# Sigmoid attention with its context loaded in 6 KB pieces a period ahead, and its output product as three f16 products

## The chip, the cores and the metric

The kernel runs on one core of one Trainium2 chip. The metric is the device time of one execution in microseconds (us), taken as the median over several runs. One further execution was recorded by the hardware profiler; the rows shown here are from it.

## The reference, cut to what matters

The program is a stack of four layers on a batch of 32 samples. Each layer adds a cross-attention to `x` (32 x 56 x 128) and then a feed-forward part with experts. All attentions read the same context `ctx` (32 x 1500 x 128, f32). The change touches the attention of the first layer, which has a sigmoid in place of the softmax, and the way in which the context rows lie in memory, which the third layer's attention reads as well.

```
q      = LN(x) @ Wq.T + bq                      # 56 x 64 for one sample
k      = ctx @ Wk.T + bk                        # 1500 x 64
alpha  = sigmoid(q k^T / sqrt(128)) * keep      # 56 x 1500; keep drops the keys that the mask rules out
x      = x + alpha @ ctx                        # 56 x 128
```

The kernel multiplies `q` by `Wk` first, so the score product runs over the 128 context features.

## The kernel before

The whole program keeps `x` on the chip as `xT` (128 features x 1792 columns, 32 samples of 56). It is a chain of phases. Each phase is a block in which every engine runs its own list of instructions, ordered only by semaphores; between phases all engines meet. The order of the phases is: layer norm, sigmoid attention (`sigmoid_attention`, lines 185 to 389), experts; query-softmax attention "a1", experts; key-softmax attention "a2" (`key_softmax_attention`, lines 962 to 1412, called with `proj=None`), experts; a third softmax attention, experts.

**Loops.** `over_pairs` (line 52) writes the step for the first pairs of samples out, then makes a hardware loop over the middle pairs, then writes the last pair out. The sigmoid attention has two pairs written out ahead of the loop and one behind it, so 13 turns of the loop of two samples each; a2 has one ahead, 14 turns and one behind. The code of one output product stands 8 times in TensorE's list of the sigmoid phase. `reach(eng, sem, k, per, off)` (line 41) makes an engine wait until semaphore `sem` has counted `per*k + off`.

**Sigmoid attention, one sample n (two buffers of everything, index n mod 2).** Its 1500 keys are 12 tiles of 125.

- SyncE (lines 233 to 239) loads `ctxT[n+2]` (128 partitions of 6000 bytes) when the scores of n are done, and then the context rows `cx[n+1]` (125 partitions, each 12 rows of 512 bytes which lie 64,000 bytes apart in memory) when the output product of n-1 is done. Both kinds of load, and later loads of the phase, are issued on one queue in this order.
- TensorE, at step n: 12 transposes of the sigmoids of n-1 (line 266); three score products of n with 500 columns (line 275); one transpose of the output of n-2 (`turn`, line 283); the output product of n-1, 12 f32 matmuls of 128 columns that accumulate in one bank (line 292). An f32 matmul stands as two MATMUL records in the trace.
- ScalarE: the sigmoid of n over 56 x 1500 (line 331), then the copy of the output of n-1 out of PSUM (`leave`, line 325).
- VectorE: `mask` (line 369) multiplies the transposed sigmoids of n-1 by `keep` into `alpha` (125 x 672); `pick` (lines 359 and 360) takes the queries of n+1; `add` (line 377) adds the output of n-2 to `xT`.

Ahead of the first sample SyncE loads the weights, `ctxT[0]`, the mask, `ctxT[1]` and `cx[0]` (lines 222 to 229). VectorE waits for the mask, makes `keep` (line 346) and only then copies the queries out of PSUM (line 349). The order of work is written out by hand; no planner is in it.

**Key-softmax attention a2.** TensorE works on tiles of 128 query rows, 7 for a sample: nine f16 matmuls of 500 columns (line 1142), 12 transposes (line 1155), 36 f16 matmuls of 128 columns (line 1173) and a transpose (line 1184). GpSimd splits the context rows, loaded with the same 512-byte pieces as above (line 1063), into two f16 parts (lines 1096 and 1099). TensorE's first score waits for the queries of sample 0, which come back from memory (`qx_in[0]`).

Of the kernel before, what the change touches and what calls it, by code (L numbers as in the profile page):

```python
# [14 lines left out]
F16 = mybir.dt.float16  # L15
# [3 lines left out]
ALU = mybir.AluOpType  # L19
# [50 lines left out]
def samples(k):  # L70

    for j in range(2):
        yield j, isinstance(k, int) and k == 0 and j == 0, isinstance(k, int) and k == NPAIR - 1 and j == 1
# [111 lines left out]
def sigmoid_attention(ph, xT, xnT, ctxT_d, ctx_d, mask_d, wqT_d, bq_d, wk_d, bk_d, ident, psum, ahead=()):  # L185

# [3 lines left out]
    with ExitStack() as ctx:  # L194
# [9 lines left out]

        sig = [sb(f"sig{i}", [D, LK]) for i in range(2)]
        alpha = [sb(f"alpha{i}", [KT, NT, LQ]) for i in range(2)]
        y = [sb(f"y{i}", [D, D]) for i in range(2)]
        weights_in, mask_in, keep_done, cleared = sem("weights_in"), sem("mask_in"), sem("keep_done"), sem("cleared")
        q_ready, q_done, qk_ready, qk_done, qb_ready, qb_done = map(
# [10 lines left out]
        @block.sync  # L220
        def _(sp):
            sp.dma_start(wqT[:], wqT_d).then_inc(weights_in, 16)
            sp.dma_start(wk[:], wk_d).then_inc(weights_in, 16)
            sp.dma_start(bq[:], bq_d).then_inc(weights_in, 16)
            sp.dma_start(bk[:], bk_d).then_inc(weights_in, 16)
            sp.dma_start(ctxT[0][:], ctxT_d[0]).then_inc(ctxT_in[0], 16)
            sp.dma_start(masked[:], mask_d).then_inc(mask_in, 16)
            sp.dma_start(ctxT[1][:], ctxT_d[1]).then_inc(ctxT_in[1], 16)
            sp.dma_start(cx[0][:], ctx_d[0]).then_inc(cx_in[0], 16)

            def step(k):
                for j, _, last in samples(k):
                    if not (isinstance(k, int) and k == NPAIR - 1):
                        reach(sp, s_ready, k, 2, j + 1)
                        sp.dma_start(ctxT[j][:], ctxT_d[2 * k + j + 2]).then_inc(ctxT_in[j], 16)
                    if not last:
                        reach(sp, o_ready, k, 2, j)
                        sp.dma_start(cx[1 - j][:], ctx_d[2 * k + j + 1]).then_inc(cx_in[1 - j], 16)
            over_pairs(sp, step, PEELED)
            for to, source, loaded in ahead:  # L240
                sp.dma_start(to, source).then_inc(loaded, 16)

        @block.tensor
        def _(pe):
# [40 lines left out]
            def output(k, j):  # L285

                i = 1 - j
                reach(pe, alpha_done, k, 2, j)
                pe.wait_ge(cx_in[i], (k + j) * 16)
                reach(pe, y_done, k, 2, j - 1)  # L290
                for t in range(NT):
                    last = nc.tensor.matmul(psum[0:LQ, O_BANK, 0:D], alpha[i][:, t, :], cx[i][:, t, :],
                                            start=t == 0, stop=t == NT - 1)
                last.then_inc(o_ready, 1)

            def step(k):
# [14 lines left out]
        @block.scalar  # L311
        def _(act):
            for c in range(NCH):
                act.wait_ge(q_ready, c + 1)
                nc.scalar.activation(qT[:, c * CH:(c + 1) * CH], psum[0:DK, c, 0:CH], ACT.Identity,
                                     bias=bq[:]).then_inc(q_done, 1)

            act.wait_ge(cleared, 4)

            def leave(k, j):  # L320

                i = 1 - j
                reach(act, o_ready, k, 2, j)
                reach(act, yT_ready, k, 2, j - 2)
                nc.scalar.activation(y[i][0:LQ, :], psum[0:LQ, O_BANK, 0:D], ACT.Copy).then_inc(y_done, 1)

            def step(k):
                for j, first, _ in samples(k):
                    reach(act, s_ready, k, 2, j + 1)
                    reach(act, sigT_ready, k, 2, j - 1)  # L330
                    nc.scalar.activation(
                        sig[j][0:LQ, :].rearrange("q (a n) -> q a n", a=3), psum[0:LQ, S_BANKS, 0:500],
                        ACT.Sigmoid, bias=bias[j][:], scale=SCALE).then_inc(sig_done, 1)
                    if not first:
                        leave(k, j)
            over_pairs(act, step, PEELED)
            leave(NPAIR, 0)

        @block.vector
        def _(dve):  # L340
# [2 lines left out]
                nc.vector.memset(sig[i][:], 0.0).then_inc(cleared, 1)  # L343
            dve.wait_ge(mask_in, 16)

            nc.vector.tensor_scalar(keep[:], masked[:], 1.0, None, ALU.not_equal).then_inc(keep_done, 1)
            for c in range(NCH):
                dve.wait_ge(qk_ready, c + 1)
                nc.vector.tensor_copy(qkT[:, c * CH:(c + 1) * CH], psum[:, 4 + c, 0:CH]).then_inc(qk_done, 1)
# [12 lines left out]
            def mask(k, j):  # L362

                i = 1 - j
                b = 2 * k + j - 1
                reach(dve, sigT_ready, k, 2, j)
                reach(dve, o_ready, k, 2, j - 2)
                split = lambda x: x.rearrange("p (a t) q -> p a t q", a=3)
                nc.vector.tensor_tensor(
                    split(alpha[i][:]), psum[0:KT, T_BANKS, :].rearrange("p a (t q) -> p a t q", t=4)[:, :, :, 0:LQ],  # L370
                    split(keep[:, b, :].unsqueeze(2).broadcast_to([KT, NT, LQ])), ALU.mult).then_inc(alpha_done, 1)

            def add(k, j):

# [6 lines left out]
            def step(k):  # L381
                for j, first, last in samples(k):
                    if not first:
                        mask(k, j)
                    if not last:
                        reach(dve, s_ready, k, 2, j)
                        reach(dve, sig_done, k, 2, j)
                        pick(*((k, 1) if j == 0 else (k + 1, 0)))
                    if not (isinstance(k, int) and k == 0):
                        add(k, j)  # L390
# [568 lines left out]
    return pieces  # L959


def key_softmax_attention(ph, name, xnT, ctxT_d, ctx_d, source, dest, query_weights, proj, scale, ident, ones, masks, psum):

# [11 lines left out]
    with ExitStack() as ctx:  # L977
# [142 lines left out]
        def _(pe):  # L1120
# [106 lines left out]
            def step(k):  # L1227
                for j, first, last_sample in samples(k):
                    for r in range(RT):
                        s = RT * j + r  # L1230
                        if r == 0:
# [3 lines left out]
                            else:  # L1235
# [2 lines left out]
                        scores(k, j, r, s)  # L1238
                        rest(k, j, r, s, not (first and r < 1), not (first and r < 2), not (first and r < 3),
                             not last_sample, proj and not first)  # L1240
            over_pairs(pe, step)
            for s in range(3):
                rest(NPAIR, -1, s, s, s < 1, s < 2, True, False, False)
# [1702 lines left out]
def build(nc, a, out):  # L2946

    with ExitStack() as ctx:
# [44 lines left out]
        norm("n0")  # L2993
        with ExitStack() as kept:
            held = ExpertWeights(nc, kept, ctx, "e0", 128, 3, 352, a["L0_ffn_w1"], a["L0_ffn_w3"], a["L0_ffn_w2"], None)
            sigmoid_attention(ph, xT, xnT, a["ctxT"], a["ctx"].rearrange("b (t p) d -> b p t d", p=KT),
                              a["mask"], a["L0_xattn_WqT"], col("L0_xattn_bq"), a["L0_xattn_Wk"], col("L0_xattn_bk"), ident,
                              psum, ahead=held.loads())
            held.pairs(kept)
# [23 lines left out]
        with nc.sbuf_tensor("w_out2", [D, H, D], F32) as w_out:  # L3023
            with nc.sbuf_tensor("w_in2", [D, H, D], F32) as w_in:
                with ExitStack() as held:
# [4 lines left out]
                                for n, to in zip(names, weights)])  # L3030
                    folded_weights(ph, weights, weights_in, a["L2_xattn_gate"].rearrange("(o d) -> o d", o=1), bo[1],
                                   w_in, w_out, psum)
                key_softmax_attention(ph, "a2", xnT, a["ctxT"], a["ctx"].rearrange("b (t p) d -> b p t d", p=KT),
                                      qx2_d, ox_d, w_in, None, 64.0 ** -0.5, ident, ones, None, psum)
            output_projection(ph, "o2", xT, ox_d, w_out, bo[1], psum)
        norm("n5")
        experts(ph, "e2", xT, xnT, None, a["L2_ffn_w_gateT"], a["L2_ffn_w_upT"], a["L2_ffn_w_downT"], None,
# [89 lines left out]
```

## Time and profile before

| | us |
|---|---|
| median of 3 runs | 4190.12 |
| lowest and highest run | 4185.22, 4194.77 |
| the profiled execution's own time | 4192.19 |
| its span, first to last instruction | 4190.3 |

The span is less than the execution's time by 1.9 us. TensorE is busy for 3734.1 us of the span, VectorE for 2728.3, ScalarE for 2271.2 and GpSimd for 1566.2. In the views, PE is TensorE's matmul side and PEld its weight loads, DVE is VectorE, ACT is ScalarE, POOL is GpSimd and SP is SyncE; a "q" behind a name is that engine's sequencer. Times of a view count from the start of the span. The sigmoid attention lies at about 29 to 396 us, a2's samples at about 1753 to 2972 us.

### The profile page before, as it was taken

To read this page: it belongs to the slowest core of one execution; us is meant where nothing else is said; L and a number is where in the kernel's file an instruction comes from. 1 tells how busy PE (TensorE), PEld (TensorE's weight loads), DVE (VectorE), ACT (ScalarE), POOL (GpSimd) and SP (SyncE) were. 2 spreads that over 40 slices of the span, in tenths; PEclk is the share of its full clock that TensorE was granted. 3 is DMA by queue.
4 is the path that set the end of the run, shared out by engine and by line. 5 is a ranking of instruction groups with operands and counts; after the bars stand their busy time and mean duration, and the time that the engine had idled before them with its cause. 6 is when DMAs were issued, how large, how long until landed. Compare 5 with 4: busy or idle time off the path is not lost. (4 is left out here: it accounts for less than half of the span.)

```text
span 4190.3 us, 102801 instructions
## 1 busy us (share of the span) xinstructions
PE 3734.1 (89%) x35756; PEld 2596.3 (62%) x35756; DVE 2728.3 (65%) x5149; ACT 2271.2 (54%) x4737; POOL 1566.2 (37%) x1063
## 2 busy tenths in 40 slices
PE   6776669999999587899999999999869999999868
PEld 3554546666666365588888888888525555555546
DVE  2111528888888743688888888888266667777653
ACT  2112337777777343466666666666235666666623
POOL 0001527777777442232333332332022333333234
PEclk9888889999999798899999999999978999999979
DMA  4444133333333112522112111211322222222302
GB/s 123 138 140 129 49 94 100 94 91 99 96 89 92 61 31 53 194 68 71 59 63 70 66 65 56 70 66 37 150 56 73 69 78 73 73 73 73 103 25 57
DMA packets 224026, 342.39 MB, mean 82 GB/s; under 512 B 26207, under 2 KB 157020, under 8 KB 223102
## 3 DMA queue, kind: packets, MB, share of 16 engines
q1 hardware_dynamic: 211582, 323.73, 26.3%
q0 software_dynamic: 6720, 13.78, 1.3%
q10 hardware_dynamic: 5568, 2.75, 0.3%
q8 instruction: 104, 1.70, 0.2%
q14 instruction: 52, 0.43, 0.0%
HBM read 210.11 MB, written 40.83 MB: 60 GB/s over the span
## 5 line engine op out<-in xcount | busy, mean ns | idle before, releaser
L1274 ACT ACTIVATE a_pThi<-psum 125x512 f16<-125x512 f32 x672 | 380.6, 601 | 430.9 <-PE psum L1155 430.9
L1840 DVE TENSOR_REDUCE a_tops<-psum 112x2 f32<-112x1000 f32 x384 | 444.0, 1195 | 173.5 <-PE psum L1607 173.5
L1376 DVE TENSOR_REDUCE a_tops<-psum 128x1 f32<-128x500 f32 x672 | 435.9, 678 | 100.1 <-PE psum L1142 100.1
L935 DVE TENSOR_REDUCE a_ntop<-psum 125x16 bf16<-125x896 f32 x384 | 417.2, 1086 | 127.0 <-PE psum L745 120.3
L880 POOL TENSOR_TENSOR a_f<-a_p 125x896 f32<-125x896 f32 x192 | 400.6, 2086 | 212.9 <-ACT a_p L824 212.5
L1173 PE MATMUL psum<-a_vhi,a_pThi 125*128 125x128 f16 x2688 | 474.1, 219 | 0.4 <-DVE a_a L1357 0.4
L1173 PE MATMUL psum<-a_vhi,a_pTlo 125*128 125x128 f16 x2688 | 472.6, 219 | 0.0
L1173 PE MATMUL psum<-a_vlo,a_pThi 125*128 125x128 f16 x2688 | 472.2, 219 | 0.0
L1736 ACT ACTIVATE a_p<-psum 125x448 f32<-125x448 f32 x768 | 375.7, 541 | 164.1 <-PE psum L1644 159.5
L1142 PE MATMUL psum<-a_cThi,a_qx 128*128 128x500 f16 x1344 | 431.8, 376 | 18.5 <-issue 14.8
L824 ACT ACTIVATE a_p<-psum 125x448 f32<-125x448 f32 x768 | 375.5, 541 | 122.2 <-PE psum L753 117.6
L1325 DVE TENSOR_TENSOR a_pTlo<-psum,a_pThi 125x512 f16<-125x512 f32 x672 | 422.5, 684 | 1.9 <-ACT a_pThi L1274 0.4
L1290 ACT ACTIVATE a_p<-psum,a_shift 128x1000 f32<-128x1000 f32 x448 | 393.4, 893 | 19.1 <-DVE a_shift L1386 19.1
L1155 PE MATMUL psum<-ident,a_p 128*125 128x128 f32 x2688 | 379.1, 277 | 0.0
L1155 PEld LDWEIGHTS psum<-ident,a_p 128*125 128x125 f32 x2688 | 346.8, 188 | 30.7 <-issue 0.3
L1090 POOL TENSOR_TENSOR a_cThi<-a_ctxT,ones 128x1500 f16<-128x1500 f32 x32 | 86.0, 2686 | 630.5 <-PE psum L1142 560.3
L1772 POOL TENSOR_TENSOR a_khi<-a_k,ones 128x500 f16<-128x500 f32 x96 | 97.9, 1020 | 518.7 <-ACT a_k L1714 518.7
L1173 PEld LDWEIGHTS psum<-a_vlo,a_pThi 125*128 125x128 f16 x2688 | 263.2, 98 | 5.1
L1173 PEld LDWEIGHTS psum<-a_vhi,a_pThi 125*128 125x128 f16 x2688 | 262.2, 98 | 0.6 <-issue 0.6
L1173 PEld LDWEIGHTS psum<-a_vhi,a_pTlo 125*128 125x128 f16 x2688 | 261.9, 97 | 0.0
L1142 PE MATMUL psum<-a_cTlo,a_qx 128*128 128x500 f16 x672 | 252.1, 375 | 0.0
L763 PE MATMUL psum<-a_p,a_vz 125*32 125x224 f32 x3072 | 224.3, 364 | 7.3 <-DVE a_vz L907 3.2
(368 smaller groups left out, 8124.9 us busy)
## 6 DMA issues: line engine op xcount, KB each, us to landing
a_ctxT<-in_ctxT SPq DMA_DIRECT2D x96, 750.0 KB, 4.4
a_ks<-a_khi SPq DMA_DIRECT2D x512, 93.8 KB, 2.1
a_ks<-a_klo SPq DMA_DIRECT2D x384, 93.8 KB, 2.1
sa_ctxT<-in_ctxT SPq DMA_DIRECT2D x32, 750.0 KB, 15.3
sa_cx<-in_ctx SPq DMA_DIRECT2D x32, 750.0 KB
a_cx<-in_ctx SPq DMA_DIRECT2D x32, 750.0 KB
qx_scratch<-a_stage SPq DMA_DIRECT2D x4, 3584.0 KB, 10.8
a_qx<-qx_scratch SPq DMA_DIRECT2D x32, 448.0 KB, 3.4
```

The lines of the kernel that those rows point to most:

```text
L824: nc.scalar.activation(p[:, s % RING, 8 * a:8 * a + 8, :].rearrange("p h q -> p (h q)"), psum[0:KT, 2 * (s % 2) + a, 0:HALF], ACT.Exp, sca ...
L880: nc.gpsimd.tensor_tensor(f28[u % 2][:], pt[:, :, 0:28], pt[:, :, 28:56], ALU.add).then_inc(half_done, 1)
L935: nc.vector.tensor_reduce(ntop[s % 2][:].rearrange("p (a h) -> p a h", a=2), psum[0:KT, 2 * (s % 2):2 * (s % 2) + 2, 0:HALF].rearrange("p ...
L1142: last = nc.tensor.matmul(psum[:, m, 0:500], qx[j][:, q, r * 128:(r + 1) * 128], cT[j][c][:, keys], start=n == 0, stop=n == 2)
L1155: last = nc.tensor.transpose(psum[0:KT, T_BANK + i, m * D:(m + 1) * D], p[s % 2][:, t * KT:(t + 1) * KT], ident[:])
L1173: last = nc.tensor.matmul(psum[:, O_BANK, 0:c.stop - c.start], pT[s % 2][x][:, t, :], vs[j][y][:, t, c], start=t == 0 and n == 0, stop=t = ...
L1274: nc.scalar.activation(pT[s % 2][0][:, 4 * i:4 * i + 4, :].rearrange("p t n -> p (t n)"), psum[0:KT, T_BANK + i, :], ACT.Copy).then_inc(hi ...
L1290: nc.scalar.activation(p[s % 2][:].rearrange("p (a n) -> p a n", a=3)[:, at:to, :], psum[:, at:to, 0:500], ACT.Exp, bias=shift[:, s:s + 1] ...
L1325: nc.vector.tensor_tensor(pT[s % 2][1][:, t, :], psum[0:KT, T_BANK + i, :].rearrange("p (t n) -> p t n", t=4), pT[s % 2][0][:, t, :], ALU. ...
L1376: nc.vector.tensor_reduce(tops[:, s, m:m + 1], psum[:, m, 0:500], AX.X, ALU.max).then_inc(tops_done, 1)
L1736: nc.scalar.activation(p[s % NP][:, 2 * a:2 * a + 2, :].rearrange("p g n -> p (g n)"), bank(n)[0:KT, 0:HALVES], ACT.Exp, scale=scale).then ...
L1840: nc.vector.tensor_reduce(tops[0:QTOP, 2 * half:2 * half + 2, i, m], psum[0:QTOP, pair_at(n):pair_at(n) + 2, 0:500], AX.X, ALU.max).then_i ...
```

## The change

Three things are changed. The context rows are laid out in memory so that the 12 rows of one partition lie side by side: a load is then 125 pieces of 6144 bytes. They are loaded two samples ahead, as soon as VectorE has read the old ones. The output product of the sigmoid attention runs in f16: both `alpha` and the context rows are split into a leading f16 part and the f16 rest, and three products (leading x leading, leading x rest, rest x leading) replace the f32 one. The leading parts are made by ScalarE, the rests by VectorE. `keep` carries a factor 2^14, which the copy out of PSUM takes off again. In a2, TensorE gets 130 waits for `qx_in[0]` ahead of its first pair of samples.

```diff
@@ sigmoid_attention
+    POWER = 2.0 ** 14
+        a16 = [[sb(f"a16{i}{x}", [KT, NT, LQ], F16) for x in ("hi", "lo")] for i in range(2)]
+        c16 = [[sb(f"c16{i}{x}", [KT, NT, D], F16) for x in ("hi", "lo")] for i in range(2)]
+        a_hi, a_lo, c_hi, c_lo = sem("a_hi"), sem("a_lo"), sem("c_hi"), sem("c_lo")
@@ SyncE
             sp.dma_start(ctxT[0][:], ctxT_d[0]).then_inc(ctxT_in[0], 16)
+            sp.dma_start(cx[0][:], ctx_d[0]).then_inc(cx_in[0], 16)
             sp.dma_start(masked[:], mask_d).then_inc(mask_in, 16)
             sp.dma_start(ctxT[1][:], ctxT_d[1]).then_inc(ctxT_in[1], 16)
-            sp.dma_start(cx[0][:], ctx_d[0]).then_inc(cx_in[0], 16)
+            sp.dma_start(cx[1][:], ctx_d[1]).then_inc(cx_in[1], 16)
...
                     if not (isinstance(k, int) and k == NPAIR - 1):
                         reach(sp, s_ready, k, 2, j + 1)
                         sp.dma_start(ctxT[j][:], ctxT_d[2 * k + j + 2]).then_inc(ctxT_in[j], 16)
-                    if not last:
-                        reach(sp, o_ready, k, 2, j)
-                        sp.dma_start(cx[1 - j][:], ctx_d[2 * k + j + 1]).then_inc(cx_in[1 - j], 16)
+                        reach(sp, c_lo, k, 2, j + 1)
+                        sp.dma_start(cx[j][:], ctx_d[2 * k + j + 2]).then_inc(cx_in[j], 16)
@@ TensorE, output
-                reach(pe, alpha_done, k, 2, j)
-                pe.wait_ge(cx_in[i], (k + j) * 16)
+                reach(pe, a_lo, k, 2, j)
+                reach(pe, c_lo, k, 2, j)
                 reach(pe, y_done, k, 2, j - 1)
                 for t in range(NT):
-                    last = nc.tensor.matmul(psum[0:LQ, O_BANK, 0:D], alpha[i][:, t, :], cx[i][:, t, :],
-                                            start=t == 0, stop=t == NT - 1)
+                    for x, (of, c) in enumerate(((0, 0), (0, 1), (1, 0))):
+                        last = nc.tensor.matmul(psum[0:LQ, O_BANK, 0:D], a16[i][of][:, t, :], c16[i][c][:, t, :],
+                                                start=t == 0 and x == 0, stop=t == NT - 1 and x == 2)
@@ ScalarE
-                nc.scalar.activation(y[i][0:LQ, :], psum[0:LQ, O_BANK, 0:D], ACT.Copy).then_inc(y_done, 1)
+                nc.scalar.activation(y[i][0:LQ, :], psum[0:LQ, O_BANK, 0:D], ACT.Copy,
+                                     scale=1.0 / POWER).then_inc(y_done, 1)
+            def leading(k, j):
+                i = 1 - j
+                reach(act, alpha_done, k, 2, j)
+                reach(act, o_ready, k, 2, j - 2)
+                nc.scalar.activation(a16[i][0][:], alpha[i][:], ACT.Copy).then_inc(a_hi, 1)
             def step(k):
                 for j, first, _ in samples(k):
+                    act.wait_ge(cx_in[j], (k + 1) * 16)
+                    reach(act, o_ready, k, 2, j - 1)
+                    nc.scalar.activation(c16[j][0][:], cx[j][:], ACT.Copy).then_inc(c_hi, 1)
+                    if not first:
+                        leading(k, j)
                     reach(act, s_ready, k, 2, j + 1)
...
@@ VectorE
-            nc.vector.tensor_scalar(keep[:], masked[:], 1.0, None, ALU.not_equal).then_inc(keep_done, 1)
+            nc.vector.tensor_scalar(keep[:], masked[:], 1.0, POWER, ALU.not_equal, ALU.mult).then_inc(keep_done, 1)
@@ mask
                 reach(dve, sigT_ready, k, 2, j)
-                reach(dve, o_ready, k, 2, j - 2)
...
+                reach(dve, a_hi, k, 2, j)
+                reach(dve, o_ready, k, 2, j - 2)
+                nc.vector.tensor_tensor(a16[i][1][:], alpha[i][:], a16[i][0][:], ALU.subtract).then_inc(a_lo, 1)
@@ step, between mask and pick
+                    reach(dve, c_hi, k, 2, j + 1)
+                    reach(dve, o_ready, k, 2, j - 1)
+                    nc.vector.tensor_tensor(c16[j][1][:], cx[j][:], c16[j][0][:], ALU.subtract).then_inc(c_lo, 1)
@@ key_softmax_attention, TensorE, ahead of over_pairs; called with lead=130 in a2
+            for _ in range(lead):
+                pe.wait_ge(qx_in[0], 16)
@@ build and kernel: both attentions take a["ctx"] as it is, and the host lays it out as
-        "ctx": i["ctx_1024"]        (read as "b (t p) d -> b p t d")
+        "ctx": i["ctx_1024"].reshape(B, NT, KT, D).transpose(0, 2, 1, 3)
```

## Rows read from the trace of the kernel before

**Rows 1.** Windows, sigmoid loop: stretch; busy us (records) by engine; clock; DMA share; GB/s.

```profile
93.70:359.00 265.30, 199.57 (x1035) 140.27 (x1034) 29.26 (x96) 42.61 (x48) 0.00 (x0) 0.88 0.46 140
```

**Rows 2.** Waits of TensorE: who waited for what, us in total, times, longest.

```profile
PE psum L292 <- issue: 52.8, 15, 5.4
...
PE psum L292 <- DMA sa_cx<-in_ctx: 27.3, 13, 3.4
```

**Rows 3.** Timeline of TensorE, sigmoid phase: start, us, line, tiles, records [idle before].

```profile
236.19 2.83 PE L292 MATMUL psum<-sa_cx,sa_alpha 125*56 125x128 f32 x24 [0.60 <-DMA sa_cx<-in_ctx]
238.94 1.57 PE L266 MATMUL psum<-ident,sa_sig 128*125 128x128 f32 x12
240.45 2.72 PE L275 MATMUL psum<-sa_ctxT,sa_qk 128*56 128x500 f32 x6
243.10 0.33 PE L283 MATMUL psum<-ident,sa_y 128*128 128x128 f32 x1
247.91 4.47 PE L292 MATMUL psum<-sa_cx,sa_alpha 125*56 125x128 f32 x24 [4.48 <-issue]
```

**Rows 4.** Timeline of SyncE's DMA issues in the same stretch.

```profile
243.84 0.29 SPq L238 DMA_DIRECT2D sa_cx<-in_ctx  x1
244.32 10.36 SPq L235 DMA_DIRECT2D sa_ctxT<-in_ctxT  x1
```

**Rows 5.** The sigmoids: records, ns min/median/max, first and last start in us.

```profile
L331 ACT ACTIVATE sa_sig<-psum,sa_bias x32: 1505/1505/1507, 52.1 to 379.0; 56x1500 f32<-56x1500 f32 x32
```

**Rows 6.** DMA, 1796 to 1801 us: only context rows; packets, then queue's packets, MB, share.

```profile
DMA packets 1042, 0.54 MB, mean 108 GB/s; under 512 B 0, under 2 KB 1041, under 8 KB 1041
...
q1 hardware_dynamic: 1041, 0.53, 35.5%
```

**Rows 7.** DMA, 1743 to 1746 us: only packets of 3584 bytes.

```profile
DMA packets 352, 1.26 MB, mean 421 GB/s; under 512 B 0, under 2 KB 0, under 8 KB 352
...
q1 hardware_dynamic: 352, 1.26, 102.7%
```

**Rows 8.** DMA issues of the page: KB each, median us from issue to landing.

```profile
a_ctxT<-in_ctxT SPq DMA_DIRECT2D x96, 750.0 KB, 4.4
```

**Rows 9.** ScalarE by form: splits from SBUF; busy us, mean ns of one.

```profile
L2497 ACT ACTIVATE e_up_hi<-e_in 128x1024 f16<-128x1024 f32 x4 | 3.9, 1040 | 0.0
L2497 ACT ACTIVATE e_up_hi<-e_in 128x816 f16<-128x816 f32 x4 | 3.2, 867 | 0.0
```

**Rows 10.** VectorE by form: the rests of splits.

```profile
L2504 DVE TENSOR_TENSOR e_down_lo<-e_down,e_down_hi 128x1024 f16<-128x1024 f32 x4 | 8.9, 2274 | 0.0
...
L2908 DVE TENSOR_TENSOR e_hid1lo<-e_hid,e_hid1hi 128x512 f16<-128x512 f32 x12 | 8.2, 685 | 0.0
...
L2908 DVE TENSOR_TENSOR e_hid1lo<-e_hid,e_hid1hi 128x384 f16<-128x384 f32 x12 | 6.6, 552 | 0.0
```

**Rows 11.** Timeline of TensorE in a2: first and last of 24 f16 matmuls.

```profile
1768.76 0.22 PE L1173 MATMUL psum<-a_vhi,a_pThi 125*128 125x128 f16 x1
...
1770.04 0.22 PE L1173 MATMUL psum<-a_vhi,a_pTlo 125*128 125x128 f16 x1
```

**Rows 12.** Timeline, VectorE ahead of the first sample: mask, query copies, first pick.

```profile
38.25 0.36 DVE L346 TENSOR_SCALAR sa_keep<-sa_masked 125x384 f32<-125x384 int32 x1 [5.70 <-DMA sa_masked<-in_mask]
...
38.81 2.88 DVE L349 COPY sa_qkT<-psum 128x448 f32<-128x448 f32 x4 [0.20 <-PE psum L251]
...
45.42 0.19 DVE L359 COPY sa_qk<-sa_qkT 128x56 f32<-128x56 f32 x1
```

**Rows 13.** Timeline: the last add of the sigmoid phase.

```profile
395.28 0.21 DVE L377 TENSOR_TENSOR xT<-xT,psum 128x56 f32<-128x56 f32 x1 [10.63 <-PE psum L283]
```

**Rows 14.** TensorE's sequencer, waits that stand alone: ns min/median/max, first and last start.

```profile
L46 PEldq EVENT_SEMAPHORE  x220: 51/51/19422, 45.7 to 3951.8; - x110
```

**Rows 15.** DMA queue that carries instructions in large packets, 1830 to 1905 us.

```profile
q8 instruction: 6, 0.10, 0.6%
```

**Rows 16.** All DMA packets by size, 1905 to 2885 us.

```profile
DMA packets 50317, 63.64 MB, mean 65 GB/s; under 512 B 1378, under 2 KB 40378, under 8 KB 50316
```

More of the change, by code:

```diff
@@ L226, in _ @@
             sp.dma_start(ctxT[0][:], ctxT_d[0]).then_inc(ctxT_in[0], 16)
+            sp.dma_start(cx[0][:], ctx_d[0]).then_inc(cx_in[0], 16)
             sp.dma_start(masked[:], mask_d).then_inc(mask_in, 16)
             sp.dma_start(ctxT[1][:], ctxT_d[1]).then_inc(ctxT_in[1], 16)
-            sp.dma_start(cx[0][:], ctx_d[0]).then_inc(cx_in[0], 16)
+            sp.dma_start(cx[1][:], ctx_d[1]).then_inc(cx_in[1], 16)
             def step(k):
-                for j, _, last in samples(k):
+                for j, _, _ in samples(k):
                     if not (isinstance(k, int) and k == NPAIR - 1):
@@ L336, in _ @@
             over_pairs(act, step, PEELED)
+            leading(NPAIR, 0)
             leave(NPAIR, 0)
@@ L959, in row_pieces, with key_softmax_attention @@
     return pieces
-def key_softmax_attention(ph, name, xnT, ctxT_d, ctx_d, source, dest, query_weights, proj, scale, ident, ones, masks, psum):
+def key_softmax_attention(ph, name, xnT, ctxT_d, ctx_d, source, dest, query_weights, proj, scale, ident, ones, masks, psum, lead=0):
     nc = ph.nc
@@ L2995, in build @@
             held = ExpertWeights(nc, kept, ctx, "e0", 128, 3, 352, a["L0_ffn_w1"], a["L0_ffn_w3"], a["L0_ffn_w2"], None)
-            sigmoid_attention(ph, xT, xnT, a["ctxT"], a["ctx"].rearrange("b (t p) d -> b p t d", p=KT),
+            sigmoid_attention(ph, xT, xnT, a["ctxT"], a["ctx"],
                               a["mask"], a["L0_xattn_WqT"], col("L0_xattn_bq"), a["L0_xattn_Wk"], col("L0_xattn_bk"), ident,
@@ L3032, in build @@
                                    w_in, w_out, psum)
-                key_softmax_attention(ph, "a2", xnT, a["ctxT"], a["ctx"].rearrange("b (t p) d -> b p t d", p=KT),
-                                      qx2_d, ox_d, w_in, None, 64.0 ** -0.5, ident, ones, None, psum)
+                key_softmax_attention(ph, "a2", xnT, a["ctxT"], a["ctx"],
+                                      qx2_d, ox_d, w_in, None, 64.0 ** -0.5, ident, ones, None, psum, lead=130)
             output_projection(ph, "o2", xT, ox_d, w_out, bo[1], psum)
@@ L3083 @@
     a = {
-        "xT": i["x"].reshape(T, D).T, "ctx": i["ctx_1024"], "ctxT": i["ctx_1024"].transpose(0, 2, 1),
+        "xT": i["x"].reshape(T, D).T, "ctx": i["ctx_1024"].reshape(B, NT, KT, D).transpose(0, 2, 1, 3),
+        "ctxT": i["ctx_1024"].transpose(0, 2, 1),
         "mask": i["mask_BxS2_ik1"].reshape(B, NT, KT).transpose(2, 0, 1),
```

## The prediction

> **What bounds the kernel now.** I read the sigmoid phase alone, since two of the three edits lie in it: first its windows, then TensorE's waits and timeline, then SyncE's issues, last the DMA packets. In the loop, 24 samples take 265.3 us, 11.05 us each; TensorE is busy for 199.6 of them, VectorE for 29.3, ScalarE for 42.6 [rows 1]. No engine is full. TensorE's idle time stands in front of the output product: 27.3 us end with the context rows, 52.8 us are put down to "issue" [rows 2]. I read these as the same wait, because the two kinds alternate in front of the same line: 0.60 us for one sample, 4.48 us for the next [rows 3]. The second product then takes 4.47 us where the first took 2.83: after an idle stretch it runs in part at the lower clock level, and the loop's granted clock is 0.88 on average [rows 1, 3].
>
> Behind the wait is the DMA. SyncE issues `cx`, then needs 10.36 us to get the next `ctxT` issued [rows 4]: the descriptors of the pieces ahead of it fill the queue. Where only context rows move, 108 GB/s flow, and engines for 35.5% of 16 are busy, that is 5.7 at 19 GB/s each [rows 6]. Where large packets move on all engines it is 421 GB/s, 26.3 an engine [rows 7]. So 768,000 bytes of `cx` take 7.1 us, and as many of `ctxT` 1.8 us: 8.9 us a sample on the engines that carry both, and 11.05 with what the mixture of small and large packets loses (2.1 us). The phase is bound by the load of the context rows in 512-byte pieces.
>
> The Trainium skill ("DMA: Bandwidth & Descriptors", section "Why a DMA increments its semaphore by 16 and not by 1") says that such a load is spread over the largest number up to 16 that divides the outer dimension: for 125 partitions 5 engines. By that rule, the trace agrees (5.7 with overlap), and 6 KB pieces stay on 5 engines.
>
> **The change, part by part.**
>
> *Pieces of 6 KB.* I take the engine count as it is and the rate of the large packets: 5 x 26.3 = 131 GB/s, 5.85 us for `cx`. With `ctxT` (1.8 us on every engine) this is 7.7 us a sample. The ends: if the loss by mixing stays whole, 9.8 us; if the load spread over all 16 engines, 3.6 us, and something else would bound. I take 0.2 us of loss, since both kinds are then large: a period of 7.9 us.
>
> *Loads a period ahead.* `cx[n+2]` is issued when its rests are made. From the landing of `cx[n]` to that point: leading part of 1536 columns on ScalarE, 0.83 ns a column from the two forms, 1.04 + 0.43 = 1.47 us [rows 9]; the leading part of `alpha`, which ScalarE takes next, 672 columns, 0.87 - 0.12 = 0.75 us; on VectorE 1.04 ns a column and 0.15 us fixed, so 0.85 us for the rest of `alpha` and 1.75 us for that of the context rows [rows 10]. Sum 4.8 us. An issue lands after 4.4 us, of which 1.8 are transfer [rows 8], so 2.6 us are fixed: 7.4 us until the next load is in full flow, in which the DMA works off the other buffer's `cx` and `ctxT` (7.7 us). It just fits. Upper end: the 1024-column row of VectorE costs 2.27 us, 2.2 ns a column [rows 10]; the rest of the rows is then 3.4 us and the chain 9.1. Once the chain is longer than 7.7 us, two periods are the chain and one transfer: (9.1 + 7.7) / 2 = 8.4 us. I take the lower price, the one of the two forms that agree with each other. SyncE's issue of `ctxT` no longer stands behind 1500 pieces; `cx` is now queued behind VectorE's last subtraction, and behind it only the next `ctxT`, which is not due for a period.
>
> *The product.* 12 f32 matmuls in 2.83 us at full clock become 36 f16 ones; 24 start within 1.28 us, 0.0557 us apart [rows 11], so 2.0 us, 0.8 us less; at the lower clock level twice that, 4.0 us, against the 4.47 us of the product behind a wait. TensorE's work at full clock is 2.0 + 1.57 + 2.72 + 0.33 = 6.6 us as shown, and a little less without the overlapping ends [rows 3]. It is below 7.9, so the product's own gain is worth nothing in the loop while the load lasts longer: the load hides it. Without that cover TensorE would be the bound at about 6.5.
>
> *Splits.* They add 2.2 us to ScalarE's 1.8 us a sample and 2.6 us to VectorE's 1.2 (rows 1, divided by 24). Both stay at 4 us of 7.9. They lie ahead of the product: transposes, mask, leading part, rest take 1.6 us from mask to rest more than before, while TensorE does the scores (2.72) and `turn`. In ScalarE's list the leading part of the context waits for its load, and behind it stand the leading part of `alpha`, the sigmoid and the copy out; so the product of n-1 waits for the load of n. At a load-bound period that costs no more than the load does.
>
> *The phase summed.* First to last sigmoid: 326.9 us now [rows 5], 31 x 7.9 = 244.9 then: -82.0. From the last sigmoid's start to the end of the last add now 395.5 - 379.0 = 16.5 us [rows 13], with the last product behind a late load; then sigmoid 1.5, transposes 1.6, mask 0.9, leading 0.75, rest 0.85, product 2.0, copy, turn and add 0.8, handovers 0.4: 8.8, so -7.7. Ahead of the first sample the mask is queued behind `cx[0]`: 5.85 us later, `keep` at 44.1 instead of 38.25, then 0.36 + 2.88 us of VectorE and 0.3 for the small scaling, first pick at 47.6 instead of 45.42 [rows 12]: +2.2. Nothing here hides it.
>
> *The 130 waits in a2.* All but the first are run when the queries of sample 0 have landed, and the first score follows: nothing covers them. A wait that stands alone takes 51 ns at least [rows 14]; 130 x 0.051 = 6.6 us. Below: 0, if they overlapped; above 13, at twice as much. I take 6.6, the row's own value.
>
> *Code places.* The output product stands 8 times in TensorE's list and grows by 24 instructions each, so all later loops lie 192 further on, a2's 322. In the first turn of a2's loop 6 code packets came [rows 15]; in the 980 us after it no packet of that size [rows 16]: the loop stays resident. I cost this at nothing, because a2 stays resident where it lies now and a loop's length is not changed by either edit; the price if the new place does not hold it is a rival. The Trainium skill ("Runtime: NRT & Kernel Launch", "Instruction fetch mechanics") gives TensorE 2048 instructions in blocks of 256, and a branch out of the window a fetch.
>
> *a2's rows.* GpSimd gets them sooner; TensorE has no gap in a2 that a load ends. Nothing.
>
> Sum: -82.0 - 7.7 + 2.2 + 6.6 = -80.9 us. The profiled execution took 4192.2 us, so 4111.3; from the median of 4190.1 it is 4109.
>
> **The rivals.**
>
> *A, the load leaves the way.* If 6 KB pieces use all 16 engines, the DMA needs 3.6 us and TensorE bounds at 6.5: 31 x 6.5 = 201.5, -125.4 instead of -82.0, so 4066. For it: no row shows 6 KB pieces on 125 partitions. Against: 5.7 busy engines now.
>
> *B, the pieces bring nothing.* The context rows stay at 7.1 us and the mixing loss goes: 8.9 us a sample, 31 x 8.9 = 275.9, -51.0, so 4140. For it: 512-byte packets are whole packets already. Against: 19 GB/s an engine in rows 6, 26.3 in rows 7. The Trainium skill ("DMA: Bandwidth & Descriptors", "Specifications") has 512 bytes as enough for line rate; by that rule B would hold, and the two rows speak against it.
>
> *C, a2's loop no longer stays resident.* Each of its 14 turns, after the first, then waits at the branch for code: 13 x 3 us, taking most of a DMA's 4.4 us to landing [rows 8] for one fetch, 39 us on top: 4148. For it: 6 packets in one turn are already much of a resident loop, and the place moves by 322. Against: nothing in rows 16 stalls now.
>
> *D, slower.* ScalarE's list turns the two buffers into one chain: load, leading part, product, rest, next load, with no load under way meanwhile. Fixed 2.6, transfers 7.7 and 4.8 us of splits make 15.1 us in place of 7.9, which with 10.55 now [rows 5] is 31 x 4.55 = +141, 4332; it turns to a loss once the chain between a landing and the next flow, 7.4 us above, passes about 13.3: (13.3 + 7.7) / 2 = 10.5. Below that the other buffer hides it. For it: one late step holds three others. Against: the loads alternate over two buffers, and 7.4 is far from 13.
>
> **How the numbers follow.** Forecast 0.60, with a range of its own of 4098 to 4128 (periods of 7.6 to 8.4, waits up to 13 us); A 0.11; B 0.15; C 0.08; D 0.04; 0.02 for a sum near zero. About 8 us is what a measurement tells from no change (0.2%). All cases but D and the last are faster: 0.94, same 0.02, slower 0.04. The range takes B and C in and leaves out A and D: 4082 to 4150.
>
> **What would show it.** Right: sigmoids about 7.9 us apart; DMA at about 195 GB/s through the loop; SyncE's `ctxT` issues well under 1 us; the product in about 2 us; `keep` at 44; the first score of a2 some 7 us further behind the landing of its queries; no code packets in a2's loop after its first turn. Wrong: a period under 7 (A) or at 9 (B); packets of code in every turn of a2 (C); TensorE waiting for the leading part of `alpha` with the DMA idle (D).

## The result and the profile after

The changed kernel takes 4148.4 us (median of 5 runs, 4142.0 to 4162.1), the kernel before, beside it, 4185.3 us (5 runs). The ratio is 0.9915, with a 95% interval from 0.9887 to 0.9942: faster by 0.85%, some 37 us, where the prediction had 4109 us and 81 us less. The profiled execution took 4147.7 us (span 4145.9) against 4192.2 (span 4190.3), so 44.4 us are to be found in the traces.

The sigmoids of the kernel after, which answer to [rows 5], and one of its last additions, which answers to [rows 13] (operation, records, ns min/median/max, first and last start in us; then a timeline row: start, us, line):

```profile
L351 ACT ACTIVATE sa_sig<-psum,sa_bias x32: 1487/1491/1507, 51.5 to 332.2; 56x1500 f32<-56x1500 f32 x32
...
344.05 0.21 DVE L400 TENSOR_TENSOR xT<-xT,psum 128x56 f32<-128x56 f32 x1 [2.85 <-PE psum L289]
```

Three numbers follow. The period is (332.2 - 51.5) / 31 = 9.06 us (10.55 before; 7.9 forecast). It is a mean over all 31 gaps, the first and last of which differ: before, the first four are near 7.2 us and the later ones near 11.0; after, they are near 9.1 from the third on and 11 to 12 for the last two. The first sigmoid starts 0.6 us earlier. From the last sigmoid to the end of the last addition it is 344.26 - 332.17 = 12.1 us (16.5 before). The phase therefore ends at 344.3 instead of 395.5: 51.2 us gained. TensorE's wait ahead of a2's first score gives back the 130 waits, 21.7 us of "issue" where 14.8 stood before, +6.9. That makes -44.3 of the -44.4 us. That the rest comes to nothing is in part chance: the first score product of a1 comes 51.3 us earlier than before and its last 49.4, the first of a2 40.8 (6.9 of it are the waits) and the first of the third attention 44.3, so shifts of 2 to 3 us between the phases cancel.

What TensorE waits for now, against [rows 2], from 93.7 to 359 us (waiting line, tile waited for and its maker; us in total, times, longest):

```profile
PE psum L299 <- DVE sa_a161lo L394: 30.2, 14, 4.3
PE psum L299 <- DVE sa_a160lo L394: 25.6, 13, 2.7
```

It no longer waits for the rows themselves but for the rest of `alpha`. That is only the last link. On VectorE that rest waits for its leading part, and ScalarE makes the leading part behind the leading part of the context, which waits for the load. One period of ScalarE, and SyncE's issues in it:

```profile
207.61 1.48 ACT L346 ACTIVATE sa_c160hi<-sa_cx 125x1536 f16<-125x1536 f32 x1 [3.52 <-DMA sa_cx<-in_ctx]
209.00 0.74 ACT L340 ACTIVATE sa_a161hi<-sa_alpha 125x672 f16<-125x672 f32 x1
...
203.22 0.27 SPq L244 DMA_DIRECT2D sa_cx<-in_ctx  x1
208.11 0.36 SPq L242 DMA_DIRECT2D sa_ctxT<-in_ctxT  x1
212.42 0.27 SPq L244 DMA_DIRECT2D sa_cx<-in_ctx  x1
```

The prices of the splits are as forecast (1.48 and 0.75 us, on VectorE 0.86 and 1.75). From the start of the context's leading part at 207.61 to the next issue of `cx` at 212.42 are the 4.8 us of the prediction, and an issue of `ctxT` takes 0.36 us. What the prediction did not have is in the DMA. Two windows of the same period (stretch, us; busy us and records of PE, PEld, DVE, ACT, POOL; clock; DMA share; GB/s):

```profile
204.00:208.00 4.00, 4.00 (x19) 1.93 (x17) 0.86 (x1) 0.47 (x2) 0.00 (x0) 1.00 0.32 132
209.00:212.00 3.00, 1.22 (x12) 1.22 (x13) 2.13 (x2) 2.14 (x3) 0.00 (x0) 0.79 1.01 248
```

From 204 to 208 only the five engines that carry the rows are busy (a share of 0.32 is 5 of 16), at 132 GB/s, the 26.3 GB/s an engine that the prediction took. Of the packets that start there 53 are rows and 34 are these engines' own part of the last burst of `ctxT`; they take 237 and 230 ns on average. From 209 to 212 the next burst is in flight beside the rows. All 16 engines count as busy, yet 248 GB/s flow; [rows 7] had 421 GB/s at the same share. In the packet records from 100 to 250 us half of the 6000-byte packets take over 300 ns (a quarter take 229 or less), and the 6144-byte ones take 292 ns on average instead of 234. The five engines need 25 x 0.234 + 8 x 0.229 = 7.7 us a sample for their packets at full rate; the period is 9.06. I call the 1.36 us between them the mixing loss; the forecast had 0.2.

The packet records say where it is. From 100 to 240 us a row packet that overlaps a packet of the burst takes 315 ns on average, any other 243. Over the 25 of a sample that is 1.43 us beyond 234 ns each for those that overlap and 0.07 for the rest. Fewer than five packets are in flight for 0.3% of that time, so the five engines always have work.

My theory after this: the five engines that carry the rows bound the phase, splits and product bound nothing, and the missing 36 us are this loss. The rivals: the new chain through ScalarE and VectorE sets 9.06, or TensorE does.

### The profile page after: what moved, and what is told of

Read it like the earlier page. It is cut to its first block and busy times, and to the rows that moved or that the text cites. A ratio compares the mean times of both kernels' runs of the same rounds, so it can differ in the third digit from the quotient of the medians.

```text
span 4145.9 us, 103869 instructions
## 1 busy us (share of the span) xinstructions
PE 3701.9 (89%) x36140; PEld 2566.7 (62%) x36140; DVE 2805.6 (68%) x5213; ACT 2339.1 (56%) x4801; POOL 1567.3 (38%) x1063
## 3 DMA queue, kind: packets, MB, share of 16 engines
q8 instruction: 105, 1.72, 0.2%
## 5 line engine op out<-in xcount | busy, mean ns | idle before, releaser
L1168 PE MATMUL psum<-a_cThi,a_qx 128*128 128x500 f16 x1344 | 431.8, 376 | 25.5 <-issue 21.7
```

The costliest lines, as they stand in the source:

```text
L1168: last = nc.tensor.matmul(psum[:, m, 0:500], qx[j][:, q, r * 128:(r + 1) * 128], cT[j][c][:, keys], start=n == 0, stop=n == 2)
```

## The experiments

All in the profile's terms: P is the period of the sigmoids.

**1. The layout alone.** The kernel before, with only

```
-  a["ctx"].rearrange("b (t p) d -> b p t d", p=KT)        (both calls)
+  a["ctx"]
-  "ctx": i["ctx_1024"]
+  "ctx": i["ctx_1024"].reshape(B, NT, KT, D).transpose(0, 2, 1, 3)
```

> The kernel before with one thing of the change: the context rows lie so that each partition is one piece of 6 KB. Loads are issued where they were, the output product is f32, no waits are added in the a2 loop. Theory (mixing): in both kernels the five DMA engines that carry the context rows set the period of the sigmoid phase, and what they lose while the context's burst crosses them (1.36 us a sample in the kernel after) is the term I took at 0.2. The pieces alone take the 8.93 us of packets per sample to 7.7, so with the loss the period comes out at 8.8 to 9.3 us (before 10.55, after 9.06), and the program at 4192 - 31 x 1.5 = about 4145 in its profile, median 4132 to 4145: faster than the kernel after, since neither 6.9 us of waits nor the head is paid. Rival (order): the issue of the rows only after the product of the sample before leaves the engines idle, and only loads a period ahead cure that: period 9.6 to 10.3, time 4155 to 4178. Rival (product): with the rows there in time the f32 product and what hangs on it set the period: also near 9.6 to 10, but then TensorE waits for no DMA.

Measured: 4138.1 us (4125.2 to 4142.1), ratio 0.9865 [0.9836, 0.9893], at least as good as the whole change. P = (322.8 - 52.7) / 31 = 8.71:

```profile
L331 ACT ACTIVATE sa_sig<-psum,sa_bias x32: 1505/1505/1507, 52.7 to 322.8; 56x1500 f32<-56x1500 f32 x32
```

That is just under the forecast of 8.8. The mixing loss here is 1.0 us; the row packets that overlap the burst take 0.97 us a sample beyond full rate. The layout by itself brings the whole gain, and the rest of the change costs: 0.35 us a sample and the waits.

**2. The f32 product kept.** The kernel after, but the rows are copied in f32 to free the load's buffer, and nothing is split:

```
-  nc.scalar.activation(c16[j][0][:], cx[j][:], ACT.Copy)
+  nc.scalar.activation(c32[j][:], cx[j][:], ACT.Copy)
-  for x, (of, c) in enumerate(((0, 0), (0, 1), (1, 0))): ... a16, c16
+  nc.tensor.matmul(..., alpha[i][:, t, :], c32[i][:, t, :], start=t == 0, stop=t == NT - 1)
-  reach(sp, c_lo, k, 2, j + 1)      ... lead=130
+  reach(sp, c_hi, k, 2, j + 1)      ... lead=0
```

> The kernel after without the splits and without the f16 product: ScalarE copies the loaded rows whole into a second f32 buffer (one instruction of 1.5 us, where the leading half was taken), which frees the load's buffer a period ahead as in the change; VectorE subtracts nothing; the product is one f32 product of 12 matmuls. The 130 waits are left out too, since TensorE's code is as long as before. Theory (mixing): the product is not on the path that sets the period: 9.0 to 9.2 us as in the kernel after (9.06), and the time is 4148 less 6.9 for the waits and 1 to 2 for a shorter tail: 4137 to 4143. Rival (TensorE is a part of the bound): the f32 product costs 0.9 to 1.2 us more a sample and the period is 9.8 to 10.2, time 4165 to 4180.

Measured: 4137.0 us (4136.9 to 4141.6), ratio 0.9876 [0.9851, 0.9901]; P = (337.0 - 51.3) / 31 = 9.22. So with the f16 product and its splits the period is 0.16 us shorter while the load bounds, 5 us in all, less than the 6.9 us that their longer code costs in waits. How much of the 0.16 is the product isn't shown, since `cx` is also freed at another point: here fewer than five packets are in flight for 4.7% of the time from 100 to 240 us (0.43 us a sample), which the kernel after does not have. What ScalarE waits for from 93.7 to 300 us says who bounds:

```profile
ACT sa_c L337 <- DMA sa_cx<-in_ctx: 136.6, 22, 9.9
```

**3. The rows on 16 engines.** The kernel after, each load of rows in the sigmoid phase in two issues:

```
-  sp.dma_start(cx[j][:], ctx_d[n]).then_inc(cx_in[j], 16)
+  sp.dma_start(cx[j][0:112], ctx_d[n][0:112]).then_inc(cx_in[j], 16)
+  sp.dma_start(cx[j][112:KT], ctx_d[n][112:KT]).then_inc(cx_in[j], 16)
-  act.wait_ge(cx_in[j], (k + 1) * 16)
+  act.wait_ge(cx_in[j], (k + 1) * 32)
```

> The kernel after, each load of context rows in two issues in the sigmoid phase: 112 partitions and 13 partitions, which should lie on 16 engines (seven partitions each) and on 13 (one each) instead of on 5 engines (25 partitions each). Theory (mixing on five engines): the bound goes; 768 KB + 768 KB at the 420 GB/s that the rows of both kernels show for loads on all engines is 3.7 us a sample, less than what the computing engines need, so the period falls to 6.5 to 7.3 us and the time to 4148 - 31 x (1.8 to 2.6) = 4067 to 4092. Rival (the computing engines' chain, ScalarE's order C_hi, A_hi, sigmoid, copy, sets 9.06): the period stays above 8.7, the time above 4137. Rival (all 16 engines share a limit of 200 to 300 GB/s when two loads flow together): 1536 KB at 300 GB/s is 5.1 us, at 200 it is 7.7: period up to 8, time up to 4115.

Measured: 4068.4 us (4067.6 to 4071.2), ratio 0.971 [0.9686, 0.9734]; P = (253.4 - 50.4) / 31 = 6.55. The window of the loop from 93.7 to 240 us, of the kernel after and then of this one:

```profile
93.70:240.00 146.30, 114.77 (x893) 76.92 (x891) 59.83 (x100) 61.06 (x64) 0.00 (x0) 0.93 0.58 172
```

```profile
93.70:240.00 146.30, 146.10 (x1215) 93.76 (x1213) 81.07 (x134) 88.06 (x89) 0.00 (x0) 1.00 0.76 233
```

TensorE goes from 78% busy at a clock of 0.93 to 99.9% at 1.00. The rival in which the chain through the splits sets 9.06 is dead: the same chain runs at 6.55. The prediction's case A had the mechanism and the number (6.5 us, 4066), only not in the changed kernel. The Trainium skill ("DMA: Bandwidth & Descriptors", section "Why a DMA increments its semaphore by 16 and not by 1") gives a load as many engines as the largest divisor up to 16 of its outer dimension: 5 for 125 partitions, 16 for 112. By that rule, the traces agree: a DMA share of 0.31, 5 of 16, where only rows flow on undivided loads (run 5), and in this run 0.845 between 205 and 206 us, when only rows move.

**4. No waits ahead of a2.** The kernel after with lead=0 instead of lead=130.

> The kernel after without the 130 waits ahead of the a2 loop. Theory (code place): the loop's code then lies so that it isn't held whole, and is fetched again in every turn; the case C of the prediction: 13 turns with some 3 us each = 39 us more, and 6.9 us less for the waits: time 4175 to 4185. q8's packets then run through the whole loop (some 6 to 7 per turn). Rival: the place of the code makes no difference, the waits are a cost alone: 4141.

Measured: 4251.9 us (4246.3 to 4262.7), ratio 1.0152 [1.0122, 1.0182]. From a2's first score to the last sample's, 1315.1 us instead of 1205.5 (1205.7 before). The queue that carries instructions (queue, packets, MB, share), from 1905 to 2885 us, first without the waits, then in the kernel after:

```profile
q8 instruction: 105, 1.72, 0.8%
```

```profile
q8 instruction: 3, 0.05, 0.0%
```

The mechanism of case C is real, and the 130 waits are what averts it. The price was sized too low, at 3 us a turn: it is 109.6 us over 14 turns, 7.8 a turn. Of the window's 980 us TensorE idles for 63.2 (24 waits of "issue" ahead of a score), and its granted clock there is 0.95 instead of 1.00, so the waits are the larger part of the price; that the lower clock is the rest is likely, not shown. In the kernel after a turn has some 1,620 matmuls and weight loads by the window's records, and a packet of code is 16 KB (1.72 MB in 105). That the 130 waits work by moving the loop's start relative to where such packets begin is argued, not shown; run 8 bears on it.

**5. and 6. The burst taken away, and halved.** The kernel after, with this in the loop (run 5 also drops the waits that belong to the load; both leave work out):

```
run 5  -  sp.dma_start(ctxT[j][:], ctxT_d[2 * k + j + 2])
run 6  -  sp.dma_start(ctxT[j][:], ctxT_d[2 * k + j + 2])
       +  sp.dma_start(ctxT[j][:, 0:750], ctxT_d[2 * k + j + 2][:, 0:750])
```

> The kernel after with the transposed context loaded only for the first two samples; the later samples score against those stale two (work left out). Only the context rows flow, on their five engines. Theory (mixing): with no burst crossing them the rows need 25 packets of 234 ns = 5.85 us a sample, so the period falls by more than the burst's own 8 x 0.229 = 1.8 us: from 9.06 to 6.5 to 6.8, which is what the computing engines need (6.55 in the run with the rows on 16 engines). Rival (no loss by mixing; the rows' own issue and landing set 9.06): only the 1.8 us go, 7.2 us.

> The kernel after with only half of each transposed context (columns 0 to 749) reloaded in the loop, the other half stale (work left out): pieces of 3000 bytes, half as many bytes. Packets alone: 25 x 0.234 + 8 x some 0.12 = 6.8 us. Theory (the loss is in proportion to the time in which the two loads flow together): 0.7 us on top, 7.3 to 7.6. Rival (a fixed loss with each burst): 1.36 on top, 8.0 to 8.3. Rival (no loss): 6.8 to 6.9.

Measured, with no burst and with half of it:

```profile
L349 ACT ACTIVATE sa_sig<-psum,sa_bias x32: 1492/1506/1507, 52.0 to 259.9; 56x1500 f32<-56x1500 f32 x32
```

```profile
L351 ACT ACTIVATE sa_sig<-psum,sa_bias x32: 1488/1506/1507, 52.6 to 284.7; 56x1500 f32<-56x1500 f32 x32
```

P = 6.71 and 7.49 (4077.0 and 4104.7 us, one run each). With half a burst the packets alone need 6.8 us and the loss is 0.7; with a whole one it is 1.36. The packet records agree: row packets that overlap the burst cost 0.64 us a sample beyond full rate with half of it and 1.43 with the whole. So between these two sizes the loss goes about with the burst's bytes. With no burst 2.35 us go, more than the 1.8 of the burst's own packets, so some of the loss went with it. This is the term that the prediction had at 0.2.

Run 5 doesn't carry the line down to zero. Its window, in the terms of those above:

```profile
93.70:240.00 146.30, 145.30 (x1218) 94.11 (x1217) 80.48 (x132) 87.57 (x90) 0.00 (x0) 1.00 0.31 116
```

TensorE is busy for 145.3 of 146.3 us, and the five engines count as busy all the time too, at 116 GB/s instead of 131: a row packet takes 260 ns on average, 6.5 us for 25, not 5.85. ScalarE still waits for the rows at each sample, 18.1 us in all. The slow packets are the first of each load (up to 1.2 us). An estimate by the prediction's own formula, the chain of 7.4 us and a transfer of 5.85 over two periods, gives 6.6 us, so that here the next load may come too late to follow the last without a gap; no run tests that. (P is 6.71 by a last gap of 10.0 us; from the fifth to the 29th sigmoid it is 6.64, and 6.59 in run 3.)

**7. 16 engines without splits.** Run 1 with each load of rows in two issues as in run 3; old order, f32 product, no waits.

> The kernel before with the rows in pieces of 6 KB and each load in two issues (112 and 13 partitions, 16 engines), loads in the old order, f32 product, no splits, no waits ahead of a2. With the load out of the way TensorE sets the period, and the run shows what the f16 product is worth there. Theory: the f32 product costs 12 x some 0.24 = 2.9 us at full clock against some 2.0 of the f16 product, so the period is 7.3 to 7.7 against 6.55, and the time 4192 - 31 x (2.85 to 3.25) = 4091 to 4104. Rival (old load order starves TensorE even on 16 engines): 8 or more, 4110 or more. Rival (the splits cost as much as the f16 product saves): 6.5 to 6.8, time 4065 to 4076, below the split version by the waits.

Measured: 4081.3 us (4068.4 to 4085.5), ratio 0.9731 [0.9714, 0.9747]; P = (276.3 - 54.0) / 31 = 7.17, TensorE busy throughout at full clock:

```profile
93.70:240.00 146.30, 146.30 (x871) 97.03 (x870) 25.42 (x83) 35.52 (x40) 0.00 (x0) 1.00 0.71 215
```

The period is a little under the forecast of 7.3, and the time 10 us under its range. So with the load out of the way the f16 product is worth 7.17 - 6.55 = 0.62 us a sample, 19 us, near the 0.8 us that the prediction worked out for it at full clock. Most of it is hidden in the changed kernel (0.16 at most show in run 2).

**8. and 10. A version that beats both.** Run 3 with lead=64; in run 8 also the mask's load ahead of the first rows.

> The kernel with the rows on 16 engines, with 64 waits ahead of a2 instead of 130 and the mask loaded ahead of the first context rows. Theory (code place): the loop's code is held whole with 64 waits too, since only the distance to a block's end counts; the waits cost 64 x 0.053 = 3.4 us instead of 6.9, and the mask some 0.5 to 1.5 us earlier lets the first scores begin up to 1 us earlier: 4068.4 - 3.5 - 0.5 = 4064, 0.1% less. Rival (130 were needed): q8 carries packets in each turn as in the run without waits, and the time is 4150 or more.

> The kernel with the rows on 16 engines with 64 waits instead of 130, the mask behind the first rows as in the kernel after. By the profiles of the two runs before, the earlier mask brought the selection of the keys forward by 2.8 us but the first sigmoid back by 1.1 us (50.4 to 51.5). If that is the mask's doing, this version ends 1 us earlier than the one with the mask ahead: 4061; if it is chance, they are equal. The 64 waits show as a first a2 product 3.5 us earlier after its wait (18.1 to 18.3 us of issue idle against 21.7).

Measured: 4062.3 us (4061.9 to 4064.0), ratio 0.9696 [0.9683, 0.9709], and without the mask's move 4064.4 us (4056.1 to 4064.9), ratio 0.969 [0.9674, 0.9706]. Two halves of an expectation. The waits: a2's first score stands behind 18.1 us of "issue" in both, 3.6 less than the 21.7 of the kernel after, and a2's scores take 1205.6 us from first to last start: the loop is as fast with 64 waits as with 130. The mask: no difference. The first sigmoid at 51.5 and 51.9 us, against 50.4 in run 3, was neither its doing nor undone without it; I had read an explanation into scatter of 1 us at the head. Both are 2% under the changed kernel.

**9. The rows issued late.** The kernel after with SyncE's old order (splits and f16 product stay):

```
-  sp.dma_start(cx[1][:], ctx_d[1])      (ahead of the loop)
...
-  reach(sp, c_lo, k, 2, j + 1)
-  sp.dma_start(cx[j][:], ctx_d[2 * k + j + 2])
+  reach(sp, o_ready, k, 2, j)
+  sp.dma_start(cx[1 - j][:], ctx_d[2 * k + j + 1])
```

> The kernel after with the load order of the kernel before: the rows of the next sample are issued when the product of the sample before is done, not a period ahead when VectorE has taken the second half; splits and f16 product stay. It asks what loading a period ahead is worth. Theory (nothing, since the five engines have a backlog either way: the layout alone, in the old order, ran at 8.71 us a sample and the copied version, a period ahead, at 9.22): the period comes out at 8.6 to 9.1, at or under the 9.06 of the kernel after, time 4135 to 4150. Rival (with the splits behind the landing the old order starves TensorE: landing some 8, C_hi 1.5, C_lo 1.75, product 2.2, and waits between them, over two periods): 9.5 or more, 4160 or more.

Measured: 4375.5 us (one run), P = (557.7 - 53.3) / 31 = 16.3. My theory missed, and by more than its rival. ScalarE and SyncE in one period:

```profile
210.19 1.48 ACT L346 ACTIVATE sa_c160hi<-sa_cx 125x1536 f16<-125x1536 f32 x1 [8.52 <-DMA sa_cx<-in_ctx]
211.58 0.75 ACT L340 ACTIVATE sa_a161hi<-sa_alpha 125x672 f16<-125x672 f32 x1
...
201.39 0.29 SPq L244 DMA_DIRECT2D sa_cx<-in_ctx  x1
206.56 0.34 SPq L241 DMA_DIRECT2D sa_ctxT<-in_ctxT  x1
217.32 0.29 SPq L244 DMA_DIRECT2D sa_cx<-in_ctx  x1
```

`cx` is issued at 201.39 and lands at 210.2; 8.5 us of that ScalarE idles, and only then comes the leading part of the sample before, which the product needs, and only after that product is `cx` issued again, at 217.32. There is one load of rows per period, with one burst beside it (issued at 206.56) and never a second load of rows behind it: no byte flows from 212 to 218 us. This is case D of the prediction (15.1 us and 4332 us worked out, 16.3 and 4375 measured). TensorE's granted clock in the loop is 0.71 on average, between its two levels. So the loads a period ahead are what the splits need in this order of ScalarE's list. That they gain anything by themselves no run shows: run 1 has a shorter period without them than run 2 with them.

## Why the prediction was wrong

Its sum was -82.0 - 7.7 + 2.2 + 6.6 = -80.9 us; the traces give -46.2 - 4.4 - 0.6 + 6.9 = -44.3.

- **The period, the step that failed:** the mixing loss in "Pieces of 6 KB", taken at 0.2 us "since both kinds are then large", is 1.36 (period 9.06, packets 7.7). The packet records show it (1.43 us in row packets that overlap the burst), and run 6 has half of it with half the burst. 31 x 1.16 = 36 us, nearly the whole miss of 36.6; the tail adds 3.3, the head takes off 2.8. The mechanism (five engines at 26.3 GB/s, load-bound, product hidden) was right and runs 1 to 3 show it.
- **The loss before, 2.1 us,** was worked out under "What bounds the kernel now" and put down to the mixture of small and large packets; no row supported that. In the trace it has another form than the loss after. Fewer than five packets are in flight for 11% of the time from 100 to 240 us, 1.2 us a period: one or two of the five engines still carry rows of a load while the others have run dry. One such stretch, in the terms of [rows 1]:

```profile
220.00:221.50 1.50, 1.50 (x5) 0.46 (x4) 0.71 (x3) 0.00 (x0) 0.00 (x0) 1.00 0.15 32
```

  The row packets that start there take 37 ns on average, and 48 in the next burst (223 to 224.5 us), where the median is 27. Whether the mixture makes these engines lag isn't shown. After the change no engine runs dry (0.3%), and the loss is in the row packets of all five. So neither 0.2 nor the 2.1 of the upper end (9.8) was a measure of it; that 9.06 lies between the two is luck. The 19 GB/s an engine were also too low: 108 GB/s [rows 6] on five engines are 21.6 each, and the 5.7 counts overlapping packets twice. The 7.1 us stand.
- **The tail:** 12.1 us instead of 8.8. The sum let the last transposes follow the last sigmoid. In fact the product of the sample before, which had waited for the same late load, stands ahead of them in TensorE's list and starts at 333.20, 1 us after the sigmoid did; at the lower clock level it ends at 336.8, and the transposes start at 336.85 where the sum had 333.7. That is 3.1 of the 3.3 us.
- **The head:** the mask behind `cx[0]` is right (`keep` at 44.21, forecast 44.1; first pick 46.88 and 1.5 us late, forecast 47.6), and still the first sigmoid is 0.6 us early. Two things were not counted. ScalarE's load of its function table, 1.28 us, stood behind the first scores; now the leading part of `cx[0]` lets ScalarE load it while it waits:

```profile
42.76 1.48 ACT L346 ACTIVATE sa_c160hi<-sa_cx 125x1536 f16<-125x1536 f32 x1 [4.27 <-DMA sa_cx<-in_ctx]
44.26 1.28 ACT L351 ACT_TABLE_LOAD   x1
51.50 1.51 ACT L351 ACTIVATE sa_sig<-psum,sa_bias 56x1500 f32<-56x1500 f32 x1 [5.96 <-PE psum L281]
```

  In the kernel before, the same load started at 50.80 us, 1.3 before the sigmoid. The first six score matmuls also take 4.20 us instead of 4.91.
- **The 130 waits:** 6.9 us for 6.6. Right.
- **The product:** right on both counts: mostly hidden in the loop, 0.62 us a sample where it is not (0.8 forecast).
- **Rivals:** A's condition did not hold (5 engines). B named a period near 9 (8.9, 4140) as its sign, and the period came, for another reason: the 6 KB pieces do run at 26.3 GB/s an engine, and a mixing loss stayed. C did not happen, because of the waits. D did not happen, because of the loads a period ahead. The time that came, 4148, is just inside the range, by a cause that had no case of its own.

## What to carry to other kernels

When packets at full rate don't add up to the period, the remainder is a term with a size. Split it before it is carried over or dropped: time in which the engines that bound have nothing to do (a low DMA share) and packets that take longer than alone are different things, and a change can remove one and raise the other. Before making the work behind a load cheaper, look at how many DMA engines the load uses; here the number of partitions (125, so 5 engines) was worth 80 us on top of the change, and the f16 product paid only once that was mended. A head-of-list wait on ScalarE ties every later operation in its list to the load, which is safe only while the load is always in flight.

## What the runs showed of the hardware

- A burst on all engines with the rows beside it on five moves less than a load on all engines alone: 248 GB/s with all 16 engines counted as busy, where packets of 3584 bytes alone reach 421 [rows 7]. Half of the burst's packets are slow, though only 5 of its 16 engines also carry rows, so the limit is not only on the shared engines. With the rows in 512-byte packets on few engines beside it the burst kept 374 GB/s (kernel before, 223 to 224.5 us). What the limit is stays open, and so does why the row packets lose 1.43 us a sample in the kernel after, 0.97 in run 1 and 0.83 in run 2, where 0.43 of the 1.5 us (9.22 - 7.7) are engines without work.
- A load of 125 partitions split into 112 and 13 runs on all engines: the rows alone go from 139 GB/s (kernel after, 204 to 205.5 us) to 289 (run 3, 205 to 206 us).
- TensorE's loop of code in a2 costs 7.8 us a turn more where it is fetched again, and 64 satisfied waits ahead of it, which cost 3.3 us (18.1 against 14.8), are enough to avoid that.
- An f16 product of 36 matmuls takes about 2.0 us at full clock (run 3) and 3.7 in the tail of the kernel after, where it follows 2.7 us of idle time and the granted clock is 0.56 on average; in runs 3 and 7, with TensorE never idle, the granted clock stays at 1.00.
